# A two-layer transformer block on one core: the second mixture's weighted add goes from VectorE to ScalarE and GpSimd, with new bank places and new orders

## What was changed

In mixture 1 the expert output in bank `B_ONE` was weighed and added to the residual `xr` by four VectorE operations. Now ScalarE copies it with the weight as scale into one of two SBUF buffers, and GpSimd adds the buffer to `xr`; TensorE's next expert output waits for ScalarE's copy. Mixture 0 keeps the VectorE add. `f_out_bank(1)` moves from bank 4 to `B_TWO`, `l_bank(1)` from bank 2 to `B_TWO`, and the third place of the `warm` steps from `B_TWO` to `B_TWO + 1`. A signal, `comb_ready`, marks the combine weights. The three orders are new; `warm` stands 14 times in the new TensorE list and 16 times in the old.

```diff
@@ -90,52 +90,51 @@
 
 
 PE_ORDER = """
-    a_qk:0,0,0 a_qk:0,0,1 f_turn_x a_qk:0,1,0 f_project f_scores:0 f_scores:1 warm:0,0 warm:0,2 warm:0,1
-    warm:0,3 a_qk:0,1,1 f_turn:0 f_turn:1 a_v:0 f_scores:2 a_v:1 f_scores:3 a_pairs:0,0,0 f_values:0
-    a_pairs:0,0,1 f_turn:2 f_turn:3 a_pairs:0,1,0 f_values:1 a_pairs:0,1,1 f_out warm:3,1 a_scores:0 a_scores:1
-    warm:3,0 warm:3,3 a_scores:2 m_turn_x:0 a_values:0 m_router:0 m_up:0,0 a_scores:3 a_values:1 a_scores:4
-    m_up:0,1 m_down:0,0 m_up:0,2 a_values:2 a_scores:5 a_values:3 a_scores:6 m_down:0,1 m_up:0,3 m_down:0,2
-    m_up:0,4 a_values:4 a_scores:7 a_values:5 m_down:0,3 m_up:0,5 a_values:6 m_down:0,4 m_up:0,6 m_down:0,5
-    m_up:0,7 a_values:7 m_down:0,6 a_turn:1 a_sums:0 m_up:0,8 m_down:0,7 a_share:0 m_down:0,8 a_out:0 a_qk:1,0,0
-    a_qk:1,0,1 l_turn_x warm:1,1 a_qk:1,1,0 l_project a_qk:1,1,1 a_v:2 l_scores:0 warm:1,3 a_v:3 l_scores:1
-    warm:1,6 warm:1,0 a_pairs:1,0,0 a_pairs:1,0,1 warm:1,4 l_turn:0 warm:1,2 warm:1,5 l_values:0 l_turn:1
-    a_pairs:1,1,0 l_values:1 a_pairs:1,1,1 l_out warm:2,0 a_scores:8 a_scores:9 warm:2,2 a_scores:10 a_values:8
-    m_turn_x:1 a_scores:11 a_values:9 m_router:1 m_up:1,0 a_scores:12 m_up:1,1 a_values:10 a_scores:13 m_up:1,2
-    m_down:1,0 m_up:1,3 a_values:11 m_up:1,4 a_scores:14 a_values:12 m_up:1,5 m_down:1,1 m_up:1,6 a_scores:15
-    m_up:1,7 m_down:1,2 m_up:1,8 a_values:13 m_up:1,9 m_down:1,3 m_up:1,10 m_down:1,4 m_up:1,11 a_values:14
-    m_up:1,12 m_down:1,5 m_up:1,13 a_values:15 m_up:1,14 a_turn:0+ a_sums:1 m_down:1,6 a_share:1 m_up:1,15
-    a_out:1 m_down:1,7
+    a_qk:0,0,0 a_qk:0,0,1 f_turn_x a_qk:0,1,0 f_project f_scores:0 f_scores:1 a_qk:0,1,1 warm:0,0 warm:0,3
+    f_turn:0 f_turn:1 a_v:0 f_scores:2 a_v:1 f_scores:3 a_pairs:0,0,0 f_values:0 a_pairs:0,0,1 f_turn:2 f_turn:3
+    a_pairs:0,1,0 f_values:1 warm:0,1 warm:0,5 a_pairs:0,1,1 f_out warm:0,6 warm:0,4 warm:0,2 a_scores:0
+    a_scores:1 a_scores:2 m_turn_x:0 a_values:0 a_scores:3 m_router:0 a_values:1 a_scores:4 m_up:0,0 a_values:2
+    a_scores:5 m_up:0,1 m_down:0,0 m_up:0,2 a_values:3 a_scores:6 m_down:0,1 m_up:0,3 m_down:0,2 m_up:0,4
+    a_values:4 a_scores:7 a_values:5 m_down:0,3 m_up:0,5 a_values:6 m_down:0,4 m_up:0,6 a_values:7 m_down:0,5
+    a_turn:1 m_up:0,7 m_down:0,6 a_sums:0 m_up:0,8 m_down:0,7 a_share:0 m_down:0,8 a_out:0 a_qk:1,0,0 a_qk:1,0,1
+    l_turn_x warm:1,0 a_qk:1,1,0 l_project a_qk:1,1,1 a_v:2 l_scores:0 a_v:3 warm:1,4 l_scores:1 warm:1,1
+    warm:1,2 a_pairs:1,0,0 a_pairs:1,0,1 l_turn:0 warm:1,6 l_values:0 l_turn:1 a_pairs:1,1,0 l_values:1 warm:2,2
+    a_pairs:1,1,1 l_out a_scores:8 a_scores:9 a_scores:10 a_values:8 warm:2,1 m_turn_x:1 a_scores:11 a_values:9
+    m_router:1 m_up:1,0 a_scores:12 m_up:1,1 a_values:10 a_scores:13 m_up:1,2 m_down:1,0 m_up:1,3 a_values:11
+    m_up:1,4 a_scores:14 m_up:1,5 m_down:1,1 m_up:1,6 a_values:12 a_scores:15 m_up:1,7 m_down:1,2 m_up:1,8
+    a_values:13 m_up:1,9 m_down:1,3 m_up:1,10 m_down:1,4 m_up:1,11 a_values:14 m_up:1,12 m_down:1,5 m_up:1,13
+    a_values:15 m_up:1,14 a_turn:0+ a_sums:1 m_down:1,6 a_share:1 m_up:1,15 a_out:1 m_down:1,7
 """
 
 ACT_ORDER = """
...
     l_scores:1 a_pairs:1,0,0 l_exp:0 a_pairs:1,0,1 l_exp:1 l_values:0 l_turn:1 l_values:1 a_scores:8 a_scores:9
-    a_scores:10 a_keep:8 a_scores:11 m_up:1,0 a_keep:9 m_up:1,1 m_top_b:1 a_scores:12 m_up:1,2 a_keep:10
-    a_scores:13 m_up:1,3 a_keep:11 m_up:1,4 a_scores:14 m_up:1,5 a_keep:12 m_up:1,6 m_up:1,7 a_scores:15
-    m_up:1,8 m_up:1,9 m_up:1,10 a_keep:13 m_up:1,11 a_values:14 m_up:1,12 a_keep:14 m_up:1,13 a_keep:15
-    m_up:1,14 m_up:1,15
+    a_scores:10 a_keep:8 m_up:1,0 a_scores:11 a_keep:9 m_up:1,1 m_up:1,2 a_scores:12 a_keep:10 m_top_b:1
+    m_up:1,3 m_up:1,4 m_down:1,0 a_scores:13 a_keep:11 m_up:1,5 a_scores:14 m_up:1,6 m_down:1,1 a_keep:12
+    m_up:1,7 m_up:1,8 m_down:1,2 a_scores:15 m_up:1,9 a_keep:13 a_values:14 m_down:1,3 m_up:1,10 m_up:1,11
+    m_down:1,4 a_keep:14 m_up:1,12 m_up:1,13 m_down:1,5 a_keep:15 m_up:1,14 m_up:1,15 m_down:1,6 m_down:1,7
 """
 
 DVE_ORDER = """
...
-    l_turn_x a_qk:1,0,0 a_qk:1,0,1 l_project a_qk:1,1,0 a_scale:1,0,0 a_qk:1,1,1 a_scale:1,0,1 l_theta:0
-    a_scale:1,1,0 l_theta:1 l_turn:0 a_scale:1,1,1 l_values:1 a_pairs:1,1,0 a_pairs:1,1,1 a_values:8 l_out
-    l_norm2 a_norm:0+ l_centre2 a_add:8 m_turn_x:1 m_router:1 m_top_a:1 m_top_b:1 m_up:1,0 m_up:1,1 m_top_c:1
-    a_add:9 a_centre:0+ m_up:1,2 a_add:10 m_down:1,0 m_up:1,3 a_values:9 m_up:1,4 m_up:1,5 a_values:10
-    a_values:11 a_values:12 a_values:13 m_down:1,1 m_up:1,6 m_up:1,7 a_add:11 m_up:1,8 m_down:1,2 m_up:1,9
-    a_add:12 m_down:1,3 m_up:1,10 m_down:1,4 a_values:14 a_values:15 m_up:1,11 m_up:1,12 a_add:13 a_add:14
-    m_down:1,5 m_up:1,13 m_up:1,14 a_turn:0+ a_sums:1 a_share:1 a_add:15 m_down:1,6 m_up:1,15 a_out:1 b_norm+
-    m_down:1,7 b_centre+
...
+    a_out:0 l_turn_x a_qk:1,0,0 a_qk:1,0,1 a_qk:1,1,0 a_scale:1,0,0 l_project a_qk:1,1,1 a_scale:1,0,1 l_theta:0
+    a_scale:1,1,0 l_theta:1 l_turn:0 a_scale:1,1,1 l_values:1 a_pairs:1,1,0 a_pairs:1,1,1 l_out l_norm2
+    a_norm:0+ a_add:8 l_centre2 a_centre:0+ a_values:8 m_turn_x:1 m_router:1 m_top_a:1 a_values:9 a_add:9
+    a_values:10 a_add:10 a_add:11 a_values:11 a_add:12 a_values:12 m_top_b:1 a_add:13 m_up:1,0 m_up:1,1
+    a_values:13 m_up:1,2 m_top_c:1 m_down:1,0 m_down:1,1 m_up:1,3 m_down:1,2 a_add:14 m_up:1,4 a_values:14
+    m_up:1,5 m_up:1,6 m_up:1,7 m_down:1,3 m_down:1,4 m_up:1,8 m_up:1,9 a_values:15 a_add:15 m_up:1,10 m_up:1,11
+    m_up:1,12 m_up:1,13 m_up:1,14 m_down:1,5 a_turn:0+ a_sums:1 a_share:1 m_up:1,15 m_down:1,6 a_out:1 b_norm+
+    b_centre+ m_down:1,7
 """
 
 
@@ -169,7 +168,7 @@
         self.last = [step for step in self.steady if step[0] == 0]
 
 
-CHAIN_A, CHAIN_X, CHAIN_B, CHAIN_N = 8, 4, 34, 2
+CHAIN_A, CHAIN_X, CHAIN_B, CHAIN_N = 8, 4, 32, 2
 
 
 def program(nc, x, wr, wf, vec, out):
@@ -286,6 +285,7 @@
         th = region(0, 2 * N).rearrange("p (s n) -> p s n", s=2)
         gated = region(1024, 2 * N).rearrange("p (s n) -> p s n", s=2)
         hid = region(2048, 4 * N).rearrange("p (s n) -> p s n", s=4)
+        y_scaled_rows = region(4608, 2 * N).rearrange("p (s t d) -> p s t d", s=2, t=T)
         small = region(4096, 12 * T * 8).rearrange("p (k n) -> p k n", k=12)
 
         PS = ctx.enter_context(nc.psum_tensor("PS", [P, 8, 512], F32))
@@ -353,6 +353,8 @@
         b_xT_psum = Signal("b_xT_psum", 4)
         b_xTh = Signal("b_xTh", 4)
         b_xT = Signal("b_xT", 4)
+        comb_ready = Signal("comb_ready", 2)
+        m1_y_scaled = Signal("m1_y_scaled", E1)
         f_proj = Signal("f_proj", 3)
         fq_ready = Signal("fq_ready", 1)
         fk_ready = Signal("fk_ready", 1)
@@ -418,10 +420,10 @@
             return SHARED if s % 2 else B_TWO
 
         def f_out_bank(b):
-            return A_OUT if b else B_ONE
+            return B_TWO if b else B_ONE
 
         def l_bank(b):
-            return SHARED if b else B_ONE
+            return B_TWO if b else B_ONE
 
 
         def run(order, i, steps):
@@ -496,6 +498,15 @@
                 pool.tensor_tensor(key_sums[g % HP].rearrange("p (e q) -> p e q", e=2), pT[:, g % 3, :, 0, :],
                                    pT[:, g % 3, :, 1, :], ALU.add).then_inc(keys_added.sem, 1)
 
+            def m_down(i, k, e):
+
+                if k == 0:
+                    return
+                pool.wait_ge(m1_y_scaled.sem, m1_y_scaled.at(i, e + 1))
+                if e:
+                    pool.wait_ge(m1.y_added.sem, m1.y_added.at(i, e))
+                pool.tensor_tensor(xr[:, :, :], xr[:, :, :], y_scaled_rows[:, e % 2], ALU.add).then_inc(m1.y_added.sem, 1)
+
             def power(i, k):
                 rows = 2 if k == 0 else 1
                 pool.wait_ge(b_pow_arg.sem, b_pow_arg.at(i, k + 1))
@@ -510,7 +521,7 @@
                 pool.tensor_tensor(xl[:, :, :], xr[:, :, :], bo, ALU.add).then_inc(l_xb.sem, 1)
 
             passes(DVE_ORDER, {
-                "a_norm": a_norm, "a_qk": head_norms, "a_add": a_add, "l_turn_x": l_turn_x, "b_norm": lambda i: power(i, 0),
+                "a_norm": a_norm, "a_qk": head_norms, "a_add": a_add, "m_down": m_down, "l_turn_x": l_turn_x, "b_norm": lambda i: power(i, 0),
                 "f_norm": lambda i: power(i, 1), "l_norm": lambda i: power(i, 2), "l_norm2": lambda i: power(i, 3)})
 
 
@@ -774,7 +785,9 @@
             def m_down(i, k, e):
                 m = mixtures[k]
                 pe.wait_ge(m.hid_ready.sem, m.hid_ready.at(i, (e + 1) * m.parts))
-                if e:
+                if e and k:
+                    pe.wait_ge(m1_y_scaled.sem, m1_y_scaled.at(i, e))
+                elif e:
                     pe.wait_ge(m.y_added.sem, m.y_added.at(i, e))
                 else:
                     pe.wait_ge(m.logits_read.sem, m.logits_read.at(i, 1))
@@ -788,7 +801,7 @@
             def warm(i, where, k):
 
                 for _ in range(2):
```

(59 more changed lines are left out.)

## What the kernel has to compute

```python
x = x + attention(layernorm(x))      # 16 heads of 64, head rms norm, 50*tanh(s/50), softmax
x = x + latent_ffn(layernorm(x))     # 4-head latent attention, then mixture 0: 8 experts, top 2, and a shared one
x = x + theta_attention(layernorm(x))
x = x + mixture_1(layernorm(x))
# mixture 1 (8 experts, top 2, F = 256):
h = einsum('nc,efc->nef', flat, W1);  val, gate = h[..., :F], h[..., F:]
expert_outputs = einsum('nef,ecf->nec', val * silu(gate), W2)
out = einsum('nec,ne->nc', expert_outputs, router_weights)
```

## The kernel as it stood

| what | value |
|---|---|
| median of 3 runs | 2956.11 us (2956.06 to 2957.92) |
| profiled execution: its time, its span | 2956.53 us, 2954.7 us |
| TensorE busy | 2764.9 us, 94% |
| VectorE busy | 2175.5 us, 74% |
| ScalarE busy | 1483.2 us, 50% |
| GpSimd busy | 831.8 us, 28% |
| TensorE busy, 1028 to 1064 us (first latent attention) | 33.51 of 36 us |
| TensorE busy, 1064 to 1112 us (mixture 0) | 46.79 of 48 us |
| TensorE busy, 1112 to 1136 us (theta attention) | 22.45 of 24 us |
| TensorE busy, 1136 to 1206 us (mixture 1) | 68.63 of 70 us |

### Profiler output for the unedited kernel

One profiled execution on the slowest core, in us unless ns is written; L12 is line 12 of the kernel. 1 busy time (PEld: TensorE's weight loads), 2 busy tenths in 40 slices (PEclk: granted clock), 3 DMA queues, 4 the chain that ended last, 5 costly groups with the idle time before them and its releaser, 6 DMA issues.

```text
span 2954.7 us, 48419 instructions
## 1 busy us (share of the span) xinstructions
PE 2764.9 (94%) x18912; PEld 2053.2 (69%) x18912; DVE 2175.5 (74%) x5148; ACT 1483.2 (50%) x2561; POOL 831.8 (28%) x502
## 2 busy tenths in 40 slices
PE   5799999999999999999999999999999999999977
PEld 3567777777777767777776777767777776777755
DVE  6377777777777777777777777777777777777665
ACT  4455554545545455554545545455554545545322
POOL 3333232223323233332223323223332323323100
PEclk9999999999999999999999999999999999999979
DMA  2000000000000000000000000000000000000000
GB/s 108 4 1 3 6 3 6 3 1 6 3 6 3 7 1 3 7 3 7 3 1 6 3 6 3 6 1 3 6 3 6 3 1 6 3 7 1 5 1 4
DMA packets 19396, 19.13 MB, mean 6 GB/s; under 512 B 1121, under 2 KB 17889, under 8 KB 19041
## 3 DMA queue, kind: packets, MB, share of 16 engines
q1 hardware_dynamic: 19168, 16.03, 1.6%
HBM read 11.84 MB, written 4.19 MB: 5 GB/s over the span
## 4 chain that ended last, share of the span: by engine, by line
PE 73%; DVE 14%; ACT 7%; issue 4%; POOL 3%; DMA 0%; SPq 0%; POOLq 0%; DVEq 0%; ACTq 0%
PE PS L525 29%; PE PS L784 12%; PE PS L604 8%; PE PS L592 5%; PE PS L639 4%; PE PS L578 3%; ACT arena L879 3%; PE PS L616 2%; POOL prs L502 2%; DVE xn L1038 2%; PE PS L791 2%; PE PS L657 1%; PE PS L681 1%; PE PS L703 1%; DVE arena L1082 1%
## 5 line engine op out<-in xcount | busy, mean ns | idle before, releaser
L946 ACT ACTIVATE arena<-PS 128x512 f32<-128x512 f32 x400 | 239.0, 597 | 651.5 <-PE PS L525 651.5
L1218 DVE SCALAR_TENSOR_TENSOR arena<-arena,PS 128x512 f32<-128x512 f32 x400 | 273.8, 684 | 234.3 <-ACT arena L946 233.0
L784 PEld LDWEIGHTS PS<-WF,arena 128*128 128x128 f32 x3200 | 386.2, 192 | 80.4 <-issue 69.3
L491 POOL TENSOR_TENSOR rn<-ss,half_neg 128x16 f32<-128x16 f32 x128 | 384.0, 3018 | 194.0 <-DVE ss L1000 194.0
L784 PE MATMUL PS<-WF,arena 128*128 128x128 f32 x3200 | 417.4, 280 | 14.2 <-DVE xr L1239 12.4
L525 PE MATMUL PS<-xTh,WH 128*128 128x512 f32 x864 | 380.8, 441 | 11.4 <-DVE arena L1218 10.6
L1239 DVE SCALAR_TENSOR_TENSOR xr<-PS,comb,xr 128x128 f32<-128x128 f32 x1024 | 287.6, 343 | 118.7 <-PE PS L784 118.3
L502 POOL TENSOR_TENSOR prs<-parg,half_neg 128x8 f32<-128x8 f32 (+1 forms) x64 | 74.8, 1169 | 1032.0 <-DVE parg L1104 506.9
L525 PE MATMUL PS<-xTh,WL 128*128 128x512 f32 x864 | 343.6, 398 | 0.0
L525 PE MATMUL PS<-xTl,WH 128*128 128x512 f32 x864 | 343.5, 398 | 0.0
L854 ACT ACTIVATE pT<-PS 128x1024 f32<-128x1024 f32 x256 | 258.2, 1020 | 124.1 <-PE PS L592 123.5
(11 more groups left out here) (156 smaller groups left out, 4922.5 us busy)
## 6 DMA issues: line engine op xcount, KB each, us to landing
xin<-in_x SPq DMA_DIRECT2D x32, 128.0 KB, 2.1
out_x<-xr SPq DMA_DIRECT2D x16, 256.0 KB, 2.2
arena<-in_wr SPq DMA_DIRECT2D x7, 512.0 KB, 5.8
WF<-in_wf SPq DMA_DIRECT2D x1, 2240.0 KB, 14.3
arena<-in_wr SPq DMA_DIRECT2D x2, 578.0 KB, 7.1
arena<-in_wr SPq DMA_DIRECT2D x1, 196.0 KB, 7.5
arena<-in_wr SPq DMA_DIRECT2D x1, 144.0 KB, 5.7
VEC<-in_vec SPq DMA_DIRECT2D x1, 128.0 KB, 2.7
```

What stands on the lines that cost most here:

```text
L491: pool.tensor_tensor(rn[:, t, heads], ss[:, t, heads], half_neg[:, 0:H], ALU.pow).then_inc(rn_ready.sem, 1)
L784: last = pe.matmul(bank(B_ONE)[:, t * P:t * P + P], hid[:, s % 4, t * P:t * P + P], WF[:, m.down_col(s):m.down_col(s) + D], start=(j == 0) ...
L946: act.activation(th[:, s % 2, :], bank(B_TWO), ACT.Tanh, scale=0.5).then_inc(m.th_ready.sem, 1)
L1218: dve.scalar_tensor_tensor(gated[:, s % 2, :], th[:, s % 2, :], 1.0, bank(B_TWO), ALU.add, ALU.mult)\
```

## Forecast, written ahead of the run

TensorE, busy 94% of the span, was taken to bound the kernel. Gains of 0.9 + 0.3 + 0.1, 1.3 us a unit, over 15 units 19 us, less about 1.5 us at the end, gave 2939 us, between 2905 and 2968.

## Timing with the edit

Run time went up by 0.61%.

The changed kernel takes 2973.71 us (median of 5 runs, 2970.13 to 2978.15); the kernel before takes 2956.06 us (median of 5). The ratio is 1.0061, 95% interval 1.0051 to 1.0072: slower by 17.7 us, where 2939 us was forecast with a range of 2905 to 2968. The profiled execution of the changed kernel, the longest of its five, spans 2976.3 us, that of before 2954.7 us.

A forecast was written before the change was run, and what follows sets the result against it.

The forecast's parts named there:

- GpSimd lies off TensorE's path, because the output bank is free once ScalarE has read it: Mixture 1's weighted add: GpSimd's add, about 1.3 us, was claimed not to hold up TensorE.
- Taking the add off VectorE gives TensorE at most 0.7 us a unit in mixture 1: Second mixture's wait for the output bank: at most 0.7 us a unit to gain, none to a third expected.
- Two filler pairs fewer give 0.9 us a unit: TensorE's warm steps, 14 a unit instead of 16: 0.47 us a pair, 0.9 us a unit gained.
- The new orders give 0.3 us in all: Waits at first latent output (1.3 us a unit) and transposes of heads (1.1 us): reordering gains 0.3 us in all.
- Four ScalarE operations cost about what the four on VectorE did; the end loses 1.5 us: Mixture 1's add: ScalarE copies cost about four 343 ns VectorE operations; last unit's store waits for GpSimd, about 1.5 us.
- The strongest way to the other side: key sums held behind the experts' adds, a tanh waiting for them: GpSimd delays key sums, then ScalarE's tanh: TensorE waits 1.5 us more a unit, near 2980 us; slower overall 0.22.

## Afterwards

### Why the prediction was wrong

The kernel was forecast to gain 17 us and lost 17.7 us. The main cause is GpSimd's add. The last one of each unit runs while VectorE centres the next unit's input (subtracts the mean and scales), and stretches those four operations from 1.12 to 2.10 us, on TensorE's path. With the add cut to 16 of its 512 columns, and all else as changed, the centring took 1.12 us again, the unit fell from 177.73 to 176.78 us, and the time fell to 2956.64 us, the time before (ratio 0.9999, 0.9989 to 1.0008); 14.7 us of that fall lie in the 15 steady units of the traces. Per unit 1.3 us were forecast as gain and 0.6 us were lost; of that gap of 1.9 us the add is 0.95 us.

- *GpSimd lies off TensorE's path, because the output bank is free once ScalarE has read it.* This is the step that failed. The bank was indeed free, but GpSimd also touches SBUF beside VectorE. In the changed trace the centring operation took 1332 ns when it started beside one of these adds (15 of them) and 335 ns otherwise (49); beside the add of 16 columns it took 347 ns. The gate operation of the mixtures (a `scalar_tensor_tensor`), whose second input is in PSUM, took 687 ns beside GpSimd's adds and 686 ns otherwise. The Trainium skill, "SBUF — State Buffer", section "Who interferes with whom", states that VectorE and GpSimd share one pair of SBUF ports: outside the two-port modes a VectorE operation with at most one SBUF input uses its own pair alone and does not contend with GpSimd, and in a two-port mode, which `tensor_scalar` can enter, whichever comes first holds the pair for its whole instruction. By that rule the trace agrees for these two operations: the gate was spared, and one add of 1.3 us made one centring operation longer by 1.0 us. That the centring ran in a two-port mode no run here shows.

  The kernel before already paid this price in another place. Behind the fourth norm of a unit one of the four centring operations started beside GpSimd's key-sum add in 14 of 16 units; it took 1302 ns there, where 342 ns is the median of the others, and TensorE waited 0.5 us:

```profile
1317.11 2.08 DVE L1038 TENSOR_SCALAR xn<-xr,mv,prs 128x128 f32<-128x128 f32 x4 [0.19 <-POOL prs L502]
...
1317.71 1.39 POOL L496 TENSOR_TENSOR key_sums<-pT 128x512 f32<-128x512 f32 x1
...
1319.25 0.66 PE L657 MATMUL PS<-ident,xn 128*128 128x128 f32 x4 [0.53 <-DVE xn L1038]
```

- *Taking the add off VectorE gives TensorE at most 0.7 us a unit in mixture 1.* Misread. The source line of that wait serves both mixtures, and the wait stands in mixture 0, which keeps the VectorE add: 0.7 us a unit before and after. In mixture 1 of the 15 steady units TensorE did not wait for the add at all. The wait in the kernel before, in mixture 0 of one unit (1238.5 to 1286.8 us):

```profile
PE PS L784 <- DVE xr L1239: 0.7, 1, 0.7
```

- *Two filler pairs fewer give 0.9 us a unit.* Wrong for the two that were tried. With two pairs taken out of the theta attention of the kernel before and nothing else changed, the traced unit took 177.12 us against 177.10 us, and a wait of 0.9 us for VectorE's copy appeared in their place. These fillers have no idle time before them, but they hide the idle time of what follows them. In the changed kernel the theta attention, with five pairs instead of seven and in a new order, fell by 0.37 us; what part of that is the fillers' was not tried.

- *The new orders give 0.3 us in all.* Half right. They gave more, and lost part of it. TensorE's wait at the first latent output fell from 1.3 to 0.3 us a unit. But the exponent for the combine weights went behind a whole score step on ScalarE. VectorE waited 0.82 us for it, and its first operation behind it then started beside a key-sum add of GpSimd and took 999 ns instead of 161 ns, in 15 of 16 units; TensorE waited for VectorE. Moving that one step forward took both away, gave 0.57 us a unit back in mixture 1 and took the kernel to 2964.47 us. Taking both measured costs from the unit leaves an estimate of 177.73 - 0.95 - 0.56 = 176.2 us, 0.9 us below before, so the orders did bring something in the attention stretches. The two were not undone in one kernel.

- *Four ScalarE operations cost about what the four on VectorE did; the end loses 1.5 us.* Right. The four took 1.14 us against 1.13 us, and the stretch from the last norm to the end grew from 58.56 to 59.99 us; with the adds cut to 16 columns it was 58.97 us.

- *The strongest way to the other side: key sums held behind the experts' adds, a tanh waiting for them.* The side was right and GpSimd was named, but the mechanism was another: what was held was VectorE's centring. With all eight adds of a unit cut to 16 columns, mixture 1 kept its 64.90 us.

The 15 steady units account for 9.8 us of the two traces' difference and the last unit for 3.0 us. The rest lies in the start, which follows the clock: of the seven traced kernels, the four with TensorE at 1.2 GHz for 17 to 27 us of it took 139.7 to 142.6 us there, the three with 44 to 51 us took 145.5 to 149.0 us. The new places of VectorE's steps explain little of it: two kernels with 44.4 us at 1.2 GHz, one with the old places and one with the new, took 145.5 and 145.7 us.

### What to carry to other kernels

Before moving elementwise work to GpSimd, look at what VectorE does in the same microseconds: here a `tensor_scalar` of VectorE from SBUF to SBUF that started beside a GpSimd add of 512 columns ended only with it, and where that operation is on the path nearly the whole add is paid. The trace of the kernel before can already show such a meeting. Beside such adds, operations like the gate here, with one input in PSUM, were not slowed. A filler matmul is only worth removing if what follows it was ready; and a wait found by source line must be placed in its stretch before a gain is booked on it.

### What the runs showed of the hardware

Not every GpSimd operation holds VectorE up. The centring operation of later norms took 343 ns in the 42 cases where it started beside a power operation of GpSimd on 2 columns (0.7 us), and the scaling of heads, which has two SBUF inputs, took 1217 ns in the 95 cases beside the 2.9 us power operations on 16 columns and 1215 ns in the 33 others. The Trainium skill, "SBUF — State Buffer", section "Who interferes with whom", lets whichever comes first hold the ports for the whole instruction in a two-port mode, and has a VectorE operation with two SBUF inputs contend with a GpSimd instruction that reads SBUF; these power operations do not fit that, and the measurement decides. Beside GpSimd's adds of 512 columns, even an operation on 4 columns per partition took 999 ns (15 cases) where it takes 170 ns otherwise.
